# Splitting one f32 matmul of the first interaction layer into three passes over halves

## The diff under test

The f32 matmul of chunk 0 becomes three f32r matmuls: upper half of the filter by upper half of z, lower half of the filter by upper half of z, upper half of the filter by lower half of z. ScalarE makes the upper half zq_hi at step 5 with a copy that rounds; GpSimd makes the lower half zq_lo with a subtract, ahead of the second tree of the unit before (the tree that starts at a unit's beginning). The filter's halves are made once by VectorE in unit 0. Layer 1 now runs chunk 1, 2, 3 ahead of steps 9, 11, 13, chunk 0 ahead of step 16, and the last pass ahead of step 18 as before. The first unit's layer 1 stays as it was.

```diff
--- before.py
+++ after.py
@@ -42,7 +42,8 @@
 
 AT_PERMUTE = 1
 AT_PRODUCT = [2, 5, 8]
-AT_LAYER1 = [7, 9, 11, 13, 18]
+AT_LAYER1 = {9: 1, 11: 2, 13: 3, 16: 0, 18: LAST}
+AT_PART, AT_PART_F0 = 5, 6
 AT_HI5, AT_LO5, AT_HI, AT_LO, AT_Z1 = 10, 12, 20, 22, 23
 AT_TRANSPOSE, AT_EVACUATE, AT_COPY = 17, 17, 0
 AT_FINISH = 30
@@ -108,6 +109,11 @@
         b_rows = sb("b_rows", [P, CHUNKS + 1, W])
         z = sb("z", [P, CHUNKS, W])
         zp = sb("zp", [P, W], f32r)
+
+        zq_hi = sb("zq_hi", [P, W], f32r)
+        zq_lo = sb("zq_lo", [P, W], f32r)
+        f0q_hi = sb("f0q_hi", [P, FEATS], f32r)
+        f0q_lo = sb("f0q_lo", [P, FEATS], f32r)
 
         f1_hi = sb("f1_hi", [P, FIELDS * FEATS], f32r)
         f1_lo = sb("f1_lo", [P, FIELDS * FEATS], f32r)
@@ -218,6 +224,10 @@
         a_loaded = sem("a_loaded")
         b_loaded = [sem(f"b{part}_loaded") for part in range(NP)]
         products = sem("products")
+        zq_hi_done = sem("zq_hi_done")
+        zq_lo_done = sem("zq_lo_done")
+        f0q_hi_done = sem("f0q_hi_done")
+        f0q_lo_done = sem("f0q_lo_done")
         hi5_done = sem("hi5_done")
         lo5_done = sem("lo5_done")
         cur_done = sem("cur_done")
@@ -344,6 +354,11 @@
             for c in range(CHUNKS - 1, CHUNKS + 1):
                 turn(nc.gpsimd.tensor_copy, c).then_inc(turned[1], 1)
 
+            def lower_part(unit):
+                pool.wait_ge(zq_hi_done, unit)
+                nc.gpsimd.tensor_tensor(zq_lo[:, :], z[:, 0, :], zq_hi[:, :].bitcast(f32),
+                                        ALU.subtract).then_inc(zq_lo_done, 1)
+
             def add_up(unit, u, pair, staged=None, tiles=2):
                 if staged is not None:
                     pool.wait_ge(ids_staged, staged)
@@ -353,6 +368,8 @@
                 first = (u % 2) * J + 2 * pair
                 t = scaled[:, first:first + tiles, :, :]
                 level = sum(len(x) for x in TREES[:pair])
+                if pair == 1 and unit + 2 < UNITS:
+                    lower_part(unit + 2)
                 for n, half in TREES[pair]:
                     nc.gpsimd.tensor_tensor(t[:, :, 0:half, :], t[:, :, 0:half, :], t[:, :, n - half:n, :],
                                             ALU.add).then_inc(pool_chain, 1)
@@ -362,6 +379,8 @@
                     pool.wait_ge(finished, unit + 1)
                 nc.gpsimd.tensor_tensor(sums[:, u % 2, 2 * pair:2 * pair + tiles, :], t[:, :, 0, :], t[:, :, 1, :],
                                         ALU.add).then_inc(sums_done, tiles)
+
+            lower_part(1)
 
             def body(t, last):
                 h = 0
@@ -390,14 +409,22 @@
                 nc.tensor.transpose(a_ps[:, 0:P], x[:, dg, :, :], ident[:, :]).then_inc(transposed, 1)
 
             def layer1(unit, c, first=False):
-                if c == 0 and not first:
+                if c == 1 and not first:
                     pe.wait_ge(z1_added, unit)
                     pe.wait_ge(lo_done, unit)
                     pe.wait_ge(hi_done, unit)
-                if c < LAST:
+                if c == 0 and not first:
+                    pe.wait_ge(f0q_lo_done, 1)
+                    pe.wait_ge(zq_hi_done, unit)
+                    nc.tensor.matmul(cur_ps[:, :], f0q_hi[:, :], zq_hi[:, :], start=False, stop=False)
+                    nc.tensor.matmul(cur_ps[:, :], f0q_lo[:, :], zq_hi[:, :], start=False, stop=False)
+                    pe.wait_ge(zq_lo_done, unit)
+                    nc.tensor.matmul(cur_ps[:, :], f0q_hi[:, :], zq_lo[:, :], start=False, stop=False)
+                elif c < LAST:
                     part = [lo_c <= c < hi_c for lo_c, hi_c in PARTS].index(True)
                     pe.wait_ge(products, unit * NP + part + 1)
-                    nc.tensor.matmul(cur_ps[:, :], f0[:, c, :], z[:, c, :], start=(c == 0), stop=False)
+                    nc.tensor.matmul(cur_ps[:, :], f0[:, c, :], z[:, c, :],
+                                     start=(c == (0 if first else 1)), stop=False)
                 else:
                     pe.wait_ge(lo5_done, unit + 1)
                     nc.tensor.matmul(cur_ps[:, :], f0p[:, :], zp[:, :], start=False, stop=True).then_inc(cur_done, 1)
@@ -450,7 +477,7 @@
                         j, c = q // SPT, q % SPT
                         step = u * STEPS + q
                         if look and q in AT_LAYER1:
-                            layer1(unit + 1, AT_LAYER1.index(q))
+                            layer1(unit + 1, AT_LAYER1[q])
                         if look2 and q == AT_TRANSPOSE:
                             dg = (u + 2) % UPT
                             transpose(unit + 2, dg, t * 2 + (5 if u + 2 >= UPT else 3 if dg < EARLY else 4))
@@ -533,6 +560,11 @@
                 act.wait_ge(a_loaded, unit * (16 * REP))
                 nc.scalar.copy(a_ps[:, :], a_rows[:, :]).then_inc(a_copied, 1)
 
+            def upper_part(unit):
+                act.wait_ge(products, unit * NP + 1)
+                act.wait_ge(cur_done, unit)
+                nc.scalar.copy(zq_hi[:, :], z[:, 0, :]).then_inc(zq_hi_done, 1)
+
             def hi5(unit):
                 act.wait_ge(products, unit * NP + NP)
                 nc.scalar.copy(zp[:, :], a_ps[:, :]).then_inc(hi5_done, 1)
@@ -618,6 +650,8 @@
                             copy_a(unit + 1)
                         if look2 and q == AT_EVACUATE:
                             evacuate(unit + 2)
+                        if look and q == AT_PART:
+                            upper_part(unit + 1)
                         if look and q == AT_HI5:
                             hi5(unit + 1)
                         if unit == 1 and q == AT_DENSE:
@@ -804,6 +838,13 @@
                             product(unit + 1, AT_PRODUCT.index(q))
                         if look and q == AT_LO5:
                             lo5(unit + 1)
+                        if unit == 0 and q == AT_PART_F0:
+                            dve.wait_ge(f0_folded, 2)
+                            nc.vector.tensor_copy(f0q_hi[:, :], f0[:, 0, :]).then_inc(f0q_hi_done, 1)
+                        if unit == 0 and q == AT_PART_F0 + 4:
+                            dve.wait_ge(f0q_hi_done, 1)
+                            nc.vector.tensor_tensor(f0q_lo[:, :], f0[:, 0, :], f0q_hi[:, :].bitcast(f32),
+                                                    ALU.subtract).then_inc(f0q_lo_done, 1)
                         if 1 < unit < 5 and q == AT_DENSE_REST:
                             rest_of_dense(unit - 2)
                         if look and q == AT_LO:
```

## The computation

```python
e = stack([tbl_f[ids[:, f]] for f in range(32)], axis=1)       # (512, 32, 32) = b, h, d
x0 = prev = e
for W in (filter_0, filter_1):                                  # (1, 1024, 128), (1, 4096, 128)
    z = einsum('bhd,bmd->bhmd', x0, prev)                       # all products of two fields
    cur = relu(einsum('bpd,pn->bnd', z.reshape(b, h * m, d), W[0]))
    prev = cur; outs.append(cur)
z = sum(concatenate(outs, axis=1), axis=-1)                     # (512, 256)
y = relu(relu(concatenate([z, dense_ctx], 1) @ W_top1 + b_top1) @ W_top2 + b_top2) @ W_top3
```

## Where the time went without the edit

| what | value |
|---|---|
| time before, median of 3 | 889.72 us (889.67 to 890.99) |
| profiled execution, its own time | 891.85 us |
| span of the profile | 890.1 us |
| PE busy | 863.9 us (97%) |
| PEld busy | 653.4 us (73%) |
| DVE busy | 781.5 us (88%) |
| ACT busy | 664.5 us (75%) |
| POOL busy | 694.2 us (78%) |
| granted TensorE clock | 1.0 |
| chain that ended last | PE 87%; DVE 8%; POOL 2%; issue 2%; ACT 1%; DMA 1% |

### Profiler output for the unedited kernel

How to read it: one execution, slowest core, us unless ns; L and a number is a source line. 1 busy time by engine, 2 the same in 40 slices (tenths; PEclk the granted TensorE clock), 3 DMA queues, 4 the chain that set the end, 5 groups by cost and what they waited for, 6 DMA issues and landing times.

```text
span 890.1 us, 14040 instructions
## 1 busy us (share of the span) xinstructions
PE 863.9 (97%) x3574; PEld 653.4 (73%) x3574; DVE 781.5 (88%) x2346; ACT 664.5 (75%) x2224; POOL 694.2 (78%) x384
## 2 busy tenths in 40 slices
PE   4699999999999999999999999999999999999998
PEld 2477777777777777777777777777777777777784
DVE  7688999888989888899988888999888888988883
ACT  6477777778777877777787777778777777777783
POOL 6338999997678899998767999998776678666783
PEclk9999999999999999999999999999999999999999
DMA  7332233311233331223223122233211222322000
GB/s 208 80 91 63 75 82 83 79 37 52 71 78 81 83 79 43 56 68 80 78 78 78 50 49 72 79 83 80 78 52 41 64 77 77 78 78 64 14 1 0
DMA packets 49198, 61.42 MB, mean 69 GB/s; under 512 B 11589, under 2 KB 23649, under 8 KB 49122
## 3 DMA queue, kind: packets, MB, share of 16 engines
q1 hardware_dynamic: 45410, 58.66, 24.1%
q0 software_dynamic: 3712, 1.91, 1.5%
HBM read 56.46 MB, written 4.07 MB: 68 GB/s over the span
## 4 chain that ended last, share of the span: by engine, by line
PE 87%; DVE 8%; POOL 2%; issue 2%; ACT 1%; DMA 1%
PE y_ps L472 24%; PE y_ps L474 24%; PE y_ps L473 24%; PE cur_ps L400 13%; DVE scaled L827 4%; POOL rows L331 2%; PE cur_ps L403 1%; DVE z L668 1%; PE y_ps L515 1%; DVE z L720 1%; DVE cur_lo L687 1%; PE y_ps L432 0%; DVE z L706 0%; DVE wt_dp L697 0%; PE y_ps L498 0%
## 5 line engine op out<-in xcount | busy, mean ns | idle before, releaser
L635 ACT ACTIVATE scaled<-y_ps,x 128x128 f32<-128x128 f32 x2048 | 584.9, 375 | 166.0 <-PE y_ps L474 162.4
L827 DVE SCALAR_TENSOR_TENSOR scaled<-y_ps,x,scaled 128x128 f32<-128x128 f32 x2048 | 564.9, 345 | 81.8 <-PE y_ps L474 78.0
L357 POOL TENSOR_TENSOR scaled<-scaled 128x2048 f32<-128x2048 f32 (+2 forms) x192 | 531.6, 2769 | 121.5 <-DVE scaled L827 95.7
L472 PE MATMUL y_ps<-f_hi,cur_hi 128*128 128x512 f32 x1024 | 453.1, 442 | 2.5 <-DVE cur_lo L687 1.6
L474 PE MATMUL y_ps<-f_hi,cur_lo 128*128 128x512 f32 x1024 | 400.5, 391 | 0.0
L473 PE MATMUL y_ps<-f_lo,cur_hi 128*128 128x512 f32 x1024 | 400.2, 391 | 0.0
L472 PEld LDWEIGHTS y_ps<-f_hi,cur_hi 128*128 128x128 f32 x1024 | 192.4, 188 | 72.7 <-DVE scaled L827 32.7
L473 PEld LDWEIGHTS y_ps<-f_lo,cur_hi 128*128 128x128 f32 x1024 | 192.6, 188 | 64.5 <-issue 29.7
L474 PEld LDWEIGHTS y_ps<-f_hi,cur_lo 128*128 128x128 f32 x1024 | 192.3, 188 | 41.2
L400 PE MATMUL cur_ps<-z,f 128*128 128x512 f32 x256 | 131.8, 598 | 3.1 <-DVE z L668 2.6
L331 POOL DMA_INDIRECT rows<-tbl,ids_next x96 | 92.6, 965 | 27.1 <-issue 17.8
(11 more groups left out here) (85 smaller groups left out, 225.0 us busy)
## 6 DMA issues: line engine op xcount, KB each, us to landing
b_rows<-xt_dram SPq DMA_DIRECT2D x248, 128.0 KB, 2.6
a_rows<-xt_dram SPq DMA_DIRECT2D x124, 64.0 KB, 1.9
b_rows<-xt_dram SPq DMA_DIRECT2D x124, 64.0 KB
xt_dram<-xt SPq DMA_DIRECT2D x62, 64.0 KB
rows<-tbl,ids_next POOLq DMA_INDIRECT x96
wt_sb<-wt SPq DMA_DIRECT2D x2, 512.0 KB, 4.1
scaled<-tbl SPq DMA_DIRECT2D x8, 112.0 KB
scaled<-tbl SPq DMA_DIRECT2D x4, 140.0 KB
```

The source lines that it names most:

```text
L357: nc.gpsimd.tensor_tensor(t[:, :, 0:half, :], t[:, :, 0:half, :], t[:, :, n - half:n, :], ALU.add).then_inc(pool_chain, 1)
L472: nc.tensor.matmul(bank, hi, f1_hi[:, cols], start=True, stop=False)
L635: mul = nc.scalar.mul(scaled[:, (u % 2) * J + j, row + r, :], y_ps[step % YB][:, r, :], x[:, u, j, h:h + 1])
L827: nc.vector.scalar_tensor_tensor(a, y_ps[step % YB][:, r, :], x[:, u, j, h:h + 1], a, ALU.mult, ALU.add).then_inc(macs, 1)
```

## Measured

Change in run time: +1.4%.

The changed kernel takes 902.46 us (median of 6; 899.33 to 903.87) against 890.01 us for the kernel before in the same comparison: a ratio of 1.0138 (95% interval 1.0121 to 1.0154), 12.4 us slower. One of the six executions of the kernel before took 4964 us; neither its median nor the ratio hangs on it. The profiled execution took 903.61 us, its span is 901.8 us and its mean granted TensorE clock 0.992, against 1.000 before.

A forecast was written before the change was run, and what follows sets the result against it. TensorE was taken to set the pace where the change acts: 889.7 us less 9.3 us (5.3 from three passes, 4 from later steps) plus 8 us of waits behind GpSimd gave 888.4 us, range 880 to 896.

The forecast's parts named there:

- Three passes give back 0.17 us a unit, 5.3 us: TensorE, chunk 0: three passes take 0.69 us in place of 0.86 us, about 0.17 us in each of 31 units.
- The later steps give back 4 us: Layer 1 from step 9 instead of 7: VectorE's first product gets 1.4 us more; 4 of 10.5 us idle regained.
- ScalarE's copy goes into its idle time: ScalarE: the new copy, about 0.6 us a unit, should be taken by its idle time.
- GpSimd has no room for the subtract while it gathers: GpSimd in gathering units: already loses 0.7 us a unit, would lose about 2.4 us with the 1.4 us subtract.
- The lag ends in TensorE's waiting for the lower half at step 16, 2.7 us in each of three tiles, 8 us: TensorE at step 16, three gathering tiles: GpSimd's lag makes it wait 2.7 us each, 8 us given back.
- the 6.5 us of slack: First gathering unit: the lower half is ready about 6.5 us before step 16 wants it.
- Shifted trees stretch VectorE's sums and the gathers come late: 896 us at the worst: Rival: late gathers delay ScalarE's row copy, holding PSUM banks; shifted trees stretch VectorE's sums; about 896 us; slower overall 0.35.

## Review

### Why the prediction was wrong

The forecast was 888.4 us, with a range of 880 to 896 us; the changed kernel took 902.46 us.

The main cause of the slowdown: the 1.29 us subtract on GpSimd makes GpSimd so late, in the units in which it also gathers, that the 2048-column level of its first tree runs under VectorE's add of the layer 2 sums, and in tile 0 under VectorE's subtracts of the dense part. These read both operands from SBUF and are held until the level ends: the add took up to 4.36 us in place of 0.68 us, and five times TensorE then waited about 1.8 us for a PSUM bank at the start of a unit (3.05 and 1.91 us behind two of the dense subtracts). Added alone to the kernel before, on data that nobody reads, the subtract made it 13.8 us slower (904.15 against 890.37 us); left out of the changed kernel, it made that 19.5 us faster (882.92 against 902.46 us).

The Trainium skill, "SBUF — State Buffer", section "Who interferes with whom", says that a VectorE instruction with two SBUF inputs contends with a GpSimd instruction that reads SBUF, and that one with at most one such input does not, outside the two-port modes. The runs agree: with one operand read from PSUM (in a kernel that leaves the layer 2 sums out of its result) all 29 adds took 0.67 to 0.70 us under the same trees, and the kernel took 892.62 us.

Point by point:

- *Three passes give back 0.17 us a unit, 5.3 us.* Right. With the new steps alone the kernel took 887.87 us, with the new steps, the split and ScalarE's copy, but without the subtract, 882.92 us: 4.95 us less.
- *The later steps give back 4 us.* Too high: alone they gave 2.5 us (887.87 against 890.37 us). The 10.5 us that the weight loads of layer 1 stood idle were mostly not TensorE's loss: the new steps took away all but 1.2 us of them for these 2.5 us. With these two terms the predicted gain was 9.3 us; the changed kernel without the subtract gained 7.5 us.
- *ScalarE's copy goes into its idle time.* Right in sum: the kernel that keeps the copy and drops the subtract is the fastest of those run.
- *GpSimd has no room for the subtract while it gathers.* Right: four units of its second trees took 111.23 us after and 105.93 us before. At 25.5 us for an undisturbed unit GpSimd loses 2.3 us a unit; 2.4 us were foretold.
- *The lag ends in TensorE's waiting for the lower half at step 16, 2.7 us in each of three tiles, 8 us.* This is the step that failed. In the changed kernel nobody waited for the lower half in any unit. The lag reached TensorE first through VectorE's held operations, and at 19.5 us it cost more than twice the 8 us. The lower half was in time because those operations delayed TensorE: once the add read one operand from PSUM, the predicted wait appeared in two tiles, and once the dense subtracts were left out as well, in all three, at 1.1 to 1.2 us each, with ScalarE's wait for late gathers (6.5 us in three waits) behind it; that kernel took 887.43 us. Even there the wait is less than half of the 2.7 us; the 6.5 us of slack from which that figure was worked out came with no row.
- *Shifted trees stretch VectorE's sums and the gathers come late: 896 us at the worst.* The stretched sums, the right mechanism, stood there as a rival and were priced too low; late gathers were a small part (ScalarE waited for them once, 2.0 us). In the trace of before some adds already took up to 2.07 us beside 0.68 us, which was the sign to read: a VectorE operation that meets the 4.62 us level is held to its end. Before, an add met it once; with later trees seven adds of the second and third tile did.
- Not in the prediction at all: around the longest waits TensorE's granted clock fell from 2.4 to 1.2 GHz, and the span's mean of 0.992 stands for 7.2 us. It follows from the holds and is no cause beside them: without the subtract the clock was 1.000 again, and with the subtract alone in the kernel before it was 0.998 and the loss still 13.8 us.

Of the 19.5 us, reading one operand of the add from PSUM took away 9.8 us (892.62 us), and leaving out the dense subtracts a further 5 us (887.43 us, in a later comparison). About 4.5 us remain; in that kernel's trace TensorE waits 3.5 us for the lower half and 4.5 us for ScalarE behind the late gathers. These parts overlap, since each wait moves the others, the clock's share in them is not told apart, and the kernel without the subtract still did its dense subtracts; the split is no exact one.

### What to carry to other kernels

Work that is added to GpSimd is not priced by its own time and its own reader alone: list the VectorE operations with both operands in SBUF and ask which of GpSimd's long operations will run under them once GpSimd is later. Where one lies near the path that sets the end, take one operand from PSUM or move it in the order (the latter was not tried, and the former was tried only in a kernel that leaves the sums out); cutting the GpSimd operation into pieces issued without a wait did not help here. A few durations of one group far above its median, with the engine not idle, are the sign in the trace of before: there the median add took 0.68 us and the longest 2.07 us.

### What the runs showed of the hardware

- The hold did not end with the GpSimd instruction that ran when VectorE's add began. With the 2048-column level cut into four instructions of about 1.29 us, issued without a wait between them, the add still took 4.75 us and ended 0.56 us after the fourth; with one instruction of 4.62 us it ended 0.56 us after that one. Whether the wait between two levels is what lets VectorE in was not tried.
- An add that began 0.60 us before GpSimd's level, while GpSimd still issued a gather, was held to the end of the level as well: it took 5.74 us (in the kernel before with the subtract added).
- The 6 us around and behind a wait of 3.05 us of TensorE had a mean granted clock of 0.51. Of two waits of almost the same length in the changed kernel, 1.77 us in unit 12 and 1.76 us in unit 14, the first was followed by 6 us at 1.00, the second by 6 us at a mean of 0.72. The length of the wait alone does not tell whether the clock falls; what else decides stays open.
